# Row maxima for 256 queries at a time, and score banks of two key tiles by 256 queries

## The chip, the cores and the metric

The kernel runs on all eight NeuronCores of one Trainium2 chip, four cores on each of two dies. Every core works on two of the sixteen images and exchanges nothing with the others. The metric is device microseconds of the slowest core.

## What is computed

The input is `x`, 16 images of 96 channels by 32 x 32 pixels (1024 tokens). Two blocks follow each other, each with a group normalisation ahead of it:

```python
x = x + _L0_conv_ref(_gn(x), w_qkv, w_proj, b_proj)
x = x + _L1_conv_ref(_gn(x), gate_w, gate_b, w1, b1, w2, b2)
```

The first block is self-attention over the 1024 tokens of an image, with 8 heads of 12 dimensions:

```python
attn = jnp.einsum('bhnd,bhmd->bhnm', q, k) * SCALE
attn = jax.nn.softmax(attn, axis=-1)
out = jnp.einsum('bhnm,bhmd->bhnd', attn, v)
```

followed by a 96 x 96 projection with a bias. The second is a mixture of four experts (96 to 96 to 96 with a ReLU between), of which every token weighs its best two, with `softmax` weights of its own.

## The kernel before

**Units.** A core's attention is cut into eight units: image b (2), half of the queries (512 of 1024), group g of four heads (2). A unit has two passes over the keys. The *search* computes the scores with the queries as stationary tile (128 queries by 512 keys a bank), and VectorE takes the maximum of each row (L1433, one `tensor_reduce` for each bank, 4 tiles x 2 key halves x 4 heads = 32 for a unit). The *attention* computes the scores again, turned over (128 keys by 512 queries a bank, `score_t`, L839), with the negated maximum as two more rows of the contraction, so that ScalarE can take `exp` straight from PSUM (L1122) into `probs`. The *products* (`prob_v`, L869) multiply `probs` by V, four heads side by side in column groups of 32, 256 queries at a time, and accumulate in one bank, ACC.

**Row groups.** A head has 64 rows of the contraction (48 terms and 2 rows of the maximum are used). Heads j = 0 and j = 2 lie on partitions 0 to 63, j = 1 and j = 3 on 64 to 127 (`lane(j)`). A search or score matmul thus uses one half of the array's rows, and two of different halves can run side by side.

**Slots.** TensorE's order is written out by hand in slots. `UNIT` is 8, `ALL` is 64. The search of units 1 to 7 takes the slots 8 to 63, four banks in each (unit 0 is searched in a prologue of eight groups, `search_group`, in another way). The attention runs `LEAD` = 11 slots behind: slots 11 to 74, in each one tile of 128 keys for four heads. So slots 8 to 10 hold search alone, with warm-up matmuls (`keep_warm`, L645) between, slots 11 to 63 hold both, and slots 64 to 74 attention alone. The order inside a slot with both is:

```python
SLOT_ORDER = (("search", 0), ("score", 1), ("score", 0), ("search", 1), ("products", 0), ("rest", 0),
              ("search", 2), ("score", 3), ("score", 2), ("search", 3), ("products", 1))
```

The products of a slot are those of the key tile before. "rest" are single jobs, set down by slot in `misc_jobs`: V of an image (L697), the projections of the second image's queries and keys (`second`, L707), the output projections (`proj`, L721), the gate (L747), the hidden layer of image 0 in the last slots (`hidden`, L754), and `max`.

**The way of the maxima.** When a unit's search is over, VectorE negates its 16 columns and splits them in two parts (`negate`, L1260 to L1263), TensorE transposes them (`max_`, L713), ScalarE copies them into `mparts` (L1041), and SyncE's queue (SPq) writes them into the rows of `Qs` with two DMAs (`place_max`, L453). Unit u is searched in slots 8u to 8u+7, its `max` stands in slot 8u+8, and its attention begins in slot 8u+11.

**Banks.** The search and the single jobs share a ring of four PSUM banks, the scores rotate over three, so that a score tile waits for the `exp` of the third before it.

**Start.** SP stores the terms of keys and queries in DRAM (L430, L432, L436) and loads them back spread over the partitions (`load_terms`, L443); slot 8 waits for the keys of group 1. `place_max(0)` stands behind these loads in SP's queue. Image 0 is normalised by VectorE (first half, L1242) and ScalarE (second half, L1094), image 1 by ScalarE in slot 8 (L1130). The prologue's groups need the terms of head pair 1 (`BOTH_PAIRS` = 8 pieces of `FIRST`) from group 4 on.

**End.** After slot 74 come the last products, the last half's denominators, its projection, statistics, normalisation, gate and experts. VectorE finds the flags of the chosen experts of image 0 (`gate_flags`, L1343 to L1353) behind the last slots. `spread_to` (L765) spreads the tokens' weights over the channels, four plain f32 matmuls a half.

## Time and profile before

| | before |
|---|---|
| median of 3 runs | 259.88 us (258.97 to 260.48) |
| the profiled execution | 259.83 us |
| its span, slowest core (core 0) | 258.0 us |
| spans of the eight cores | 253.6 to 258.0 us |
| TensorE busy | 240.6 us, 93% of the span |
| VectorE busy | 203.2 us, 79% |
| ScalarE busy | 173.2 us, 67% |

All times of rows are microseconds from the span's start on core 0, unless a row says otherwise. PE is TensorE's matmuls, PEld its weight loads, DVE VectorE, ACT ScalarE, POOL GpSimd, SPq the queue of SyncE. A matmul record that follows a change of the tile shape begins with its weight load, and its end is modelled, so records overlap and their starts are what is to be compared. 1.83 us of the execution lie outside the span.

### The profile page before, as it was taken

How to read it: one execution, taken by the hardware profiler on the slowest of the kernel's cores; microseconds unless marked ns; L12 is line 12 of the kernel's file. 1: busy time of each engine (PE TensorE's matmuls, PEld its weight loads, DVE VectorE, ACT ScalarE, POOL GpSimd, SP SyncE). 2: the span in 40 equal slices, each digit the busy share in tenths (PEclk: the TensorE clock that was granted, in tenths of full speed). 3: DMA queues.
4: the chain of work that ended last, by engine and by line, in shares of the span. 5: the costliest groups of instructions: out<-in, count | busy, mean ns of one | idle time of the engine just before them, and what ended most of it. 6: DMA issues, size and time to landing. Idle time of an engine off the chain costs nothing.

```text
span 258.0 us, 4796 instructions; the slowest of 8 cores (253.6 to 258.0 us)
## 1 busy us (share of the span) xinstructions
PE 240.6 (93%) x1818; PEld 97.6 (38%) x1823; DVE 203.2 (79%) x439; ACT 173.2 (67%) x339; POOL 29.4 (11%) x29
## 2 busy tenths in 40 slices
PE   5899979998999989999999999999998999999991
PEld 1333432333344333333343333334334433346461
DVE  5798758989888988998999998999993253627762
ACT  2277630787888888886888887787986677702620
POOL 0799000011010010010000020000001000000300
PEclk9999977999999999999999999999999999999999
DMA  5426724500860369154000010000001000000202
GB/s 132 92 46 149 146 45 145 122 3 2 283 127 0 107 144 146 44 176 93 3 3 5 3 44 3 1 4 2 5 3 46 0 0 3 0 3 1 61 12 62
DMA packets 9038, 14.60 MB, mean 57 GB/s; under 512 B 2760, under 2 KB 3976, under 8 KB 9008
## 3 DMA queue, kind: packets, MB, share of 16 engines
q1 hardware_dynamic: 8672, 14.11, 22.7%
q8 instruction: 16, 0.26, 0.4%
q10 hardware_dynamic: 336, 0.11, 0.2%
q14 instruction: 14, 0.11, 0.2%
HBM read 7.34 MB, written 6.60 MB: 54 GB/s over the span
## 4 chain that ended last, share of the span: by engine, by line
PE 54%; DVE 30%; DMA 5%; SPq 4%; issue 2%; ACT 2%; ACTq 0%; DVEq 0%
DVE hm L1433 25%; PE ps L869 14%; PE ps L853 10%; PE ps L839 7%; PE ps L788 4%; PE ps L645 3%; DMA Ks<-k_terms 3%; PE ps L754 2%; DMA place<-in_ident 2%; PE ps L945 2%; PE ps L707 2%; SPq L432 2%; PE ps L721 2%; PE ps L765 2%; PE ps L747 1%
## 5 line engine op out<-in xcount | busy, mean ns | idle before, releaser
L1122 ACT ACTIVATE probs<-ps 128x512 f32<-128x512 f32 x256 | 137.7, 598 | 34.7 <-PE ps L839 31.9
L1433 DVE TENSOR_REDUCE hm<-ps 128x1 f32<-128x512 f32 x224 | 138.0, 684 | 12.3 <-PE ps L853 12.1
L853 PE MATMUL ps<-Ks,Qs 64*128 64x512 f32 x224 | 83.9, 463 | 3.2 <-DMA Ks<-k_terms 1.9
L839 PE MATMUL ps<-Qs,Ks 64*128 64x512 f32 x256 | 85.3, 445 | 1.5 <-DVE hm L1433 1.2
L869 PE MATMUL ps<-probs,V 128*32 128x256 f32 x1024 | 79.3, 390 | 1.3 <-ACT acc_sb L1070 1.2
L853 PEld LDWEIGHTS ps<-Ks,Qs 64*128 64x128 f32 x224 | 34.3, 188 | 51.3 <-DVE hm L1433 32.1
L869 PEld LDWEIGHTS ps<-probs,V 128*32 128x32 f32 x1024 | 21.4, 108 | 44.4 <-issue 22.2
L839 PEld LDWEIGHTS ps<-Qs,Ks 64*128 64x128 f32 x256 | 34.3, 184 | 8.4 <-ACT probs L1122 5.6
L645 PE MATMUL ps<-warm 128*128 128x512 bf16 x54 | 18.2, 446 | 2.2 <-DVE eps L1488 1.6
L1550 POOL TENSOR_TENSOR on<-acc_sb,den 128x512 f32<-128x512 f32 x3 | 3.9, 1284 | 97.1 <-DMA den<-r_scratch 97.1
L1568 POOL TENSOR_TENSOR split<-on,split 128x512 f32<-128x512 f32 x4 | 5.1, 1268 | 66.6 <-ACT split L1036 66.6
L1313 DVE TENSOR_SCALAR split<-ps,b_sb 128x512 f32<-128x512 f32 x6 | 4.5, 751 | 9.4 <-PE ps L754 9.4
L1249 DVE CUSTOM_DVE_ANT_0 raise_by<-ps,raise_by 128x512 f32<-128x512 f32 x16 | 10.4, 684 | 1.7 <-ACT raise_by L1080 1.7
L645 PEld LDWEIGHTS ps<-warm 128*128 128x128 bf16 x59 | 5.0, 109 | 11.7 <-issue 6.9
L1080 ACT ACTIVATE raise_by<-ps 128x512 f32<-128x512 f32 x16 | 8.7, 598 | 0.3 <-PE ps L682 0.3
L1091 ACT CAST probs<-ps 128x512 fp32r<-128x512 f32 x8 | 4.7, 585 | 5.0 <-PE ps L670 5.0
L1588 POOL TENSOR_TENSOR res<-res,X 96x512 f32<-96x512 f32 x2 | 2.5, 1260 | 40.0 <-DVE res L1373 40.0
L670 PE MATMUL ps<-xn,w_first_sb 97*128 97x512 f32 x12 | 6.5, 633 | 0.4 <-DVE xn L1242 0.4
L754 PE MATMUL ps<-xn,w_sb 96*128 96x512 f32 x12 | 6.8, 644 | 0.0
L1576 POOL MEMSET Qs<- 128x1024 f32 (+2 forms) x3 | 6.2, 2088 | 0.0
L788 PE MATMUL ps<-probs,w_sb 128*96 128x256 f32 (+1 forms) x18 | 6.0, 462 | 0.0
L788 PE MATMUL ps<-split,w_sb 128*96 128x512 f32 x12 | 6.0, 608 | 0.0
(130 smaller groups left out, 176.6 us busy)
## 6 DMA issues: line engine op xcount, KB each, us to landing
Qs<-q_terms SPq DMA_DIRECT2D x14, 192.0 KB, 3.9
q_terms<-split SPq DMA_DIRECT2D x3, 896.0 KB, 5.1
Ks<-k_terms SPq DMA_DIRECT2D x6, 384.0 KB, 6.9
k_terms<-split SPq DMA_DIRECT2D x2, 448.0 KB, 3.9
k_terms<-split SPq DMA_DIRECT2D x4, 224.0 KB, 4.5
X<-in_x SPq DMA_DIRECT2D x4, 192.0 KB, 4.3
den<-r_scratch SPq DMA_DIRECT2D x3, 256.0 KB
out<-res SPq DMA_DIRECT2D x3, 192.0 KB, 2.1
```

The costliest lines, as they stand in the source:

```text
L645: pe.matmul(ps[:, bank, :], warm[:, 0:P], warm[:, P:], start=True, stop=True)
L670: mm = pe.matmul(ps[:, bank, :], w_first_sb[:, 0 if what == "q" else 1, pair, :], moving, start=True, stop=True)
L754: pe.matmul(ps[:, MISC, :], w1_sb[:, blk * P:(blk + 1) * P], xn[0:C, 0, half * HALF:(half + 1) * HALF], start=True, stop=True).then_inc(mi ...
L788: mm = pe.matmul(ps[0:C, Y_BANKS[n // BLK + last], cols], w2_sb[:, blk, :], hdn[b][:, blk, half * HALF + cols.start:half * HALF + cols.sto ...
L839: pe.matmul(ps[:, bank, :], Ks[r, b, g, j // 2, kt * P:(kt + 1) * P], Qs[r, b, half, g, j // 2, :], start=True, stop=True).then_inc(st_rea ...
L853: pe.matmul(ps[:, bank, :], queries, Ks[r, b, g, pair, kh * HALF:(kh + 1) * HALF], start=True, stop=True).then_inc(mx_ready, 1)
L869: mm = pe.matmul(ps[VW * j:VW * (j + 1), ACC, cols], V[b][:, kt, HG * g + j, :], probs[:, a % PROB_BUFS, j, cols], start=a % HSTEPS == 0 a ...
L1080: nc.scalar.activation(raise_by[:, r % RAISE_BUFS], ps[:, bank, :], ACT.Relu).then_inc(raised_by, 1)
L1122: nc.scalar.activation(probs[:, a % PROB_BUFS, i, :], ps[:, SCORE_BANKS[n], :], ACT.Exp, scale=SCALE).then_inc(exp_done, 1)
L1249: nc.vector.tensor_tensor_reduce(out=raise_by[:, r % RAISE_BUFS], in0=ps[:, bank, :], in1=raise_by[:, r % RAISE_BUFS], scale=1.0, scalar=L ...
L1433: nc.vector.tensor_reduce(hm[u % 2][:, j, pair, qt, kh:kh + 1], ps[:, bank_of("search", n), :], AX.X, ALU.max).then_inc(max_done, 1)
L1576: ins = nc.gpsimd.memset(units.bitcast(F32), 0.0)
```

## The change

The maxima are handed over for 256 queries instead of 512: 16 quarters (`NSUBS`) in place of 8 units, each searched in four slots. A score bank holds two key tiles by 256 queries in place of one by 512; a slot computes the same number of scores. `LEAD` becomes 8, so that slots 8 to 63 hold search and attention, and slots 64 to 71 attention alone. In the diff's core:

```diff
-LEAD = 11
+LEAD = 8
-MAXIMA = tuple((u, 0, QT, UNIT * u) for u in range(NUNITS))
+QUARTERS = 2
+TILES = QT // QUARTERS
+QCOLS = TILES * P
+SUB = UNIT // QUARTERS
+NSUBS = QUARTERS * NUNITS
+GROUP_ORDER = ((0, 0), (0, 1), (0, 2), (1, 0), (1, 1), (0, 3), (1, 2), (1, 3))
-SLOT_ORDER = (("search", 0), ("score", 1), ("score", 0), ("search", 1), ("products", 0), ("rest", 0),
-              ("search", 2), ("score", 3), ("score", 2), ("search", 3), ("products", 1))
+SLOT_ORDER = (("search", 0), ("scores", (1, 0)), ("search", 1), ("products", 0), ("rest", 0),
+              ("search", 2), ("scores", (3, 2)), ("search", 3), ("products", 1))
...
-    for m in range(len(MAXIMA)):
-        put(steps_end(m), "max", m)
+    put(UNIT - 1, "max", 0)
+    for m in range(1, NSUBS):
+        put(steps_end(m) + 1, "max", m)
...
                 for j in range(2):
                     r = lane(j) + TERM_ROWS
-                    sp.dma_start(Qs[r:r + PARTS, b, half, g].bitcast(F32).rearrange("c p n -> c (p n)"),
-                                 mparts[MR * j:MR * (j + 1), :]).then_inc(mrow_in[m % 2], 16)
+                    for pair in range(HP):
+                        rows = (HP * j + pair) * MR // HP
+                        sp.dma_start(Qs[r:r + PARTS, b, half, g, pair, cols].bitcast(F32),
+                                     mparts[rows:rows + MR // HP, :]).then_inc(mrow_in[m % 2], 16)
...
-                    pe.matmul(ps[:, bank, :], Ks[r, b, g, j // 2, kt * P:(kt + 1) * P], Qs[r, b, half, g, j // 2, :],
-                              start=True, stop=True).then_inc(st_ready, 1)
+                    for part in range(2):
+                        kt = 2 * (a % SUB) + part
+                        for j in heads:
...
+                            mm = pe.matmul(ps[:, bank, part * QCOLS:(part + 1) * QCOLS],
+                                           Ks[r, b, g, j // 2, kt * P:(kt + 1) * P], Qs[r, b, half, g, j // 2, cols],
+                                           start=True, stop=True)
+                            if part == 1:
+                                mm.then_inc(st_ready, 1)
```

`prob_v` keeps its two parts of four matmuls by 256 queries; they are now two key tiles for the same queries. Other edits go with it:

- `negate` works on 8 columns instead of 16 and comes 16 times; `negate(0)` follows group 4 of the prologue, and `max` 0 stands behind group 6. Later ones stand one slot further behind the search's end than before (slot 4m+5 for quarter m, whose attention begins in slot 4m+8).
- The prologue's groups come in `GROUP_ORDER`, so head pair 1 is needed from group 3 on. V of image 0 is computed after the groups and in slot 8.
- Image 0's first half is normalised by ScalarE and its second by VectorE, image 1 by GpSimd after its memsets.
- `scale` is split in two float32r parts and `one_row_sb` copied to float32r by ScalarE, so that `spread_to` has one matmul instruction for each of its four tiles instead of two. One more weight DMA loads the second copy of `one_row`.
- The output projections stand 7 slots behind `acc_slot` instead of 8, the gate in slot 64, the six hidden blocks in slots 66 to 71, the turning of the weights behind slot 71, and `gate_flags(0)` in slot 71, directly behind the last hidden block.

## Rows read from the trace of the kernel before

**Rows 1.** Spans and granted clocks of cores: us, mean clock
```profile
core 0: 258.0 us, clock 0.986
...
core 2: 253.6 us, clock 1.000
```
**Rows 2.** Windows, core 0: length, busy us (instructions) by engine, PEclk, DMA share
```profile
35.87:45.22 9.35, 9.35 (x29) 2.76 (x30) 6.67 (x11) 1.40 (x2) 0.00 (x0) 0.66 0.31 100
45.22:194.00 148.78, 143.34 (x1293) 55.12 (x1292) 138.84 (x247) 122.21 (x235) 7.65 (x6) 1.00 0.23 57
194.00:226.50 32.50, 32.01 (x279) 13.20 (x282) 13.07 (x48) 23.19 (x48) 1.28 (x1) 1.00 0.03 10
```
**Rows 3.** Timeline, PE, slots with both: start, us, engine, line
```profile
70.52 0.49 PE L853 MATMUL ps<-Ks,Qs 64*128 64x512 f32 x1
70.52 0.72 PE L839 MATMUL ps<-Qs,Ks 64*128 64x512 f32 x2
70.86 0.39 PE L853 MATMUL ps<-Ks,Qs 64*128 64x512 f32 x1
71.18 0.64 PE L869 MATMUL ps<-probs,V 128*32 128x256 f32 x8
71.75 0.49 PE L853 MATMUL ps<-Ks,Qs 64*128 64x512 f32 x1
```
**Rows 4.** Timeline, PEld, the same half slot
```profile
70.52 0.29 PEld L839 LDWEIGHTS ps<-Qs,Ks 64*128 64x128 f32 x2
70.63 0.19 PEld L853 LDWEIGHTS ps<-Ks,Qs 64*128 64x128 f32 x1
```
**Rows 5.** Chain that ended last: start, us, engine, line
```profile
132.27 14.44 DVE hm L1433 x24
...
198.70 1.88 PE ps L747 x16
200.58 0.66 PE ps L839 x4
201.24 1.00 PE ps L869 x16
202.24 1.06 PE ps L754 x2
203.30 0.66 PE ps L839 x4
```
**Rows 6.** Timeline, PE, slot 11, the first with scores
```profile
45.56 0.62 PE L853 MATMUL ps<-Ks,Qs 64*128 64x512 f32 x2
45.79 0.39 PE L839 MATMUL ps<-Qs,Ks 64*128 64x512 f32 x1
46.49 0.50 PE L839 MATMUL ps<-Qs,Ks 64*128 64x512 f32 x1 [0.31 <-ACT probs L1122]
46.50 0.75 PE L853 MATMUL ps<-Ks,Qs 64*128 64x512 f32 x2
```
**Rows 7.** Timeline, slot 8 and the jobs ahead of it
```profile
33.20 0.81 PE L645 MATMUL ps<-warm 128*128 128x512 bf16 x3
...
35.87 0.79 PE L853 MATMUL ps<-Ks,Qs 64*128 64x512 f32 x2 [1.86 <-DMA Ks<-k_terms]
```
**Rows 8.** Timeline, ACT, end of the prologue: the last two raises of `raise_by`
```profile
32.10 1.08 ACT L1080 ACTIVATE raise_by<-ps 128x512 f32<-128x512 f32 x2 [0.26 <-PE ps L682]
```
**Rows 9.** DMA issues of SPq by line: ns min/median/max, first and last start
```profile
L453 SPq DMA_DIRECT2D Qs<-mparts x16: 610/639/755, 38.2 to 197.5; - x16
L443 SPq DMA_DIRECT2D Qs<-q_terms x14: 309/430/1202, 26.1 to 116.4; - x14
```
**Rows 10.** DMA issues of the page: KB each, median us to landing
```profile
out<-res SPq DMA_DIRECT2D x3, 192.0 KB, 2.1
...
Ks<-ones SPq DMA_DIRECT2D x4, 24.0 KB, 2.9
```
**Rows 11.** Timeline, PE, the transpose of unit 1's maxima and the search behind it
```profile
61.71 0.28 PE L713 MATMUL ps<-identity,negm_parts 128*32 128x128 f32 x1 [1.05 <-DVE negm_parts L1263]
61.92 0.50 PE L853 MATMUL ps<-Ks,Qs 64*128 64x512 f32 x1
```
**Rows 12.** Waits in slots 11 to 63: who waited, total us, times, longest
```profile
PEld ps L853 <- DVE hm L1433: 30.0, 68, 0.8
...
PE ps L869 <- ACT acc_sb L1070: 1.2, 3, 0.7
PE ps L853 <- DVE X L1287: 1.0, 2, 0.5
```
**Rows 13.** Timeline, DVE, flags of image 0 and the first step behind them
```profile
221.55 0.19 DVE L1343 TENSOR_TENSOR sel<-ge,top 128x32 f32<-128x32 f32 x1
...
224.92 0.21 DVE L1349 TENSOR_REDUCE pres<-sel 128x4 f32<-128x32 f32 x1
228.42 0.36 DVE L1300 RECIPROCAL den_t<-ps 128x32 f32<-128x32 f32 x1 [3.28 <-PE ps L729]
```
**Rows 14.** Chain, the last part of the span
```profile
247.59 0.46 PE ps L799 x4
...
248.98 1.04 PE ps L765 x8
```

More of the change, by code:

```diff
@@ L104, in share, with negated_after @@
 def share(t):
-    return max(m for m, (_, _, _, first) in enumerate(MAXIMA) if first <= t)
+    return t // SUB
 def steps_end(m):
-    _, _, tiles, first = MAXIMA[m]
-    return first + tiles * UNIT // QT
+    return (m + 1) * SUB
+def negated_after(m):
+    return 2 * FIRST_QUARTER if m == 0 else SHARED + HG * SUB * (m - 1)
 def attended(slot):
@@ L248, in search_place @@
 def search_place(t, i):
[L250 to L252 removed]
+    pair, tile = divmod(t % SUB, TILES)
+    return pair, i % 2, tile, i // 2
 def attention_mixture_kernel(nc, x, x_rest, wqk, wv, wp, gw, gb, w1, b1, w2, b2, b2_tiles, ident, gavg, spread_den,
@@ L446, in place_max @@
             def place_max(m):
-                u, tile, tiles, _ = MAXIMA[m]
-                b, half, g = unit(u)
+                b, half, g, quarter = part_of(m)
+                cols = slice(quarter * QCOLS, (quarter + 1) * QCOLS)
                 sp.wait_ge(misc_out, number["max", m] + 1)
@@ L630, in turn @@
                         ring_free(job)
-                    elif job == ("max", NUNITS - 1):
+                    elif job == ("gate", 0):
                         left_by(last_in_ring(MISC))
@@ L674, in search_group @@
                 def search_group(k):
-                    pair, qt = divmod(k, QT)
-                    if qt == 0:
+                    pair, qt = GROUP_ORDER[k]
+                    if pair not in [before for before, _ in GROUP_ORDER[:k]]:
                         pe.wait_ge(first_out, (ONE_PAIR, BOTH_PAIRS)[pair])
@@ L842, in score_m @@
                 def score_m(t, i):
-                    b, half, g = unit(share(t))
-                    pair, j, qt, kh = search_place(t, i)
+                    b, half, g, quarter = part_of(share(t))
+                    pair, j, tile, kh = search_place(t, i)
+                    qt = quarter * TILES + tile
                     n = searched(t) + i
@@ L911, in run_pass @@
                             score_m(slot, i)
-                            if a is None and i % 2:
-                                keep_warm(2 + i // 2, SC + i // 2)
-                        if what == "score" and a is not None:
-                            score_t(a, i)
+                        if what == "scores":
+                            score_pair(a, i)
                         if what == "warm" and not any(job[0] == "hidden" for job in jobs.get(slot, ())):
+                            if slot == ALL:
+                                left_by(last_in_ring(WARM_BANK))
                             keep_warm(i, WARM_BANK)
@@ L921, in run_pass @@
                             do_jobs(slot)
+                do_jobs(SLOTS - 0.5)
                 keep_warm(3, WARM_BANK)
-                for part in range(2):
-                    prob_v(ALL - 1, part)
+                prob_v(ALL - 1, 2)
                 done, spreads = 0, 0
```

228 lines of the change are left out of this document (128 added, 100 removed).

## The prediction

> **What bounds the kernel now.** I read the spans of the cores first [rows 1]. Core 0 is the slowest with 258.0 us and is the one to cost; its neighbour core 2 needs 253.6, and the difference lies ahead of slot 11, where core 0 waits 1.86 us for keys [rows 7] and then runs for a while at the lower clock (mean 0.66 between 35.87 and 45.22 [rows 2]). Then the windows by stage [rows 2]. Slots 8 to 10, with search alone, take 9.35 us; slots 11 to 63, with both, take 148.78 us (2.81 each); slots 64 to 74 and the last products take 32.50 us. In the long stage TensorE is busy 143.34 of 148.78 us and VectorE 138.84. So two engines are nearly full there, and the timeline must say which one sets the pace. Half a slot goes from 70.52 to 71.75 [rows 3]: 0.66 us for two searches and two scores, 0.57 us for the products, 1.235 us together and 2.47 us a slot. VectorE's four reductions take 4 x 14.44/24 = 2.41 us a slot [rows 5]. **TensorE sets the pace by a narrow margin**, and VectorE follows with 0.06 us to spare, so that each extra job on VectorE shows up as a wait. ScalarE, busy 122.21 us, is no bound.
>
> Adding up the stage: 53 slots of 2.47 us less one pair of products that slot 11 lacks (1.14) are 129.7 us. The single jobs (four `second`, two parts of V, six `max`, two `proj`, one mean) are about 10 us at 1.06 us for a 512-column f32 job like the hidden one [rows 5] and 0.21 for a transpose, from its start to that of the next search [rows 11]. That leaves some 9 us of real waiting, of which 1.2 and 1.0 us are named for the ACC bank and the projection's add [rows 12], and the rest is mostly search matmuls waiting for VectorE to leave a bank (the 30.0 us in that row are waits of weight loads, most of which run beside matmuls).
>
> **The inside of half a slot.** This is where I expect the change to be decided. The row groups' pair (search on rows 0 to 63, score on 64 to 127) begins at 70.52, the next pair at 70.86, the products at 71.18. The second pair's load starts at 70.63, when the first has its weights [rows 4]; so one load costs 0.11 us and the later one is hidden. In slot 11 two pairs follow each other at 45.56 and 45.79 [rows 6], so a pair of 512 columns takes 0.23 us once its weights are there. From this: 0.11 (load) + 0.23 + 0.23, and about 0.1 us until the products, in another tile shape, start: 0.66.
>
> **Part 1: two key tiles by 256 queries.** A half slot now has six matmuls in the order search (low rows, 512 columns), score (high, 256), score (low, 256), score (high, 256), score (low, 256), search (high, 512). Each half of the array still streams 1024 columns. But if matmuls begin in program order, the third can't begin before the low rows have ended the 512-column search, and the fourth waits behind it, though the high rows have been free for 0.11 us. The starts become 0.11, 0.34, 0.46 and the last search ends at 0.69 instead of 0.57: **+0.12 us a half slot**, 0.25 us a slot. That order holds is suggested by slot 11: a score waits for ScalarE until 46.49, and the search behind it, on the other rows, starts at 46.50 [rows 6]; a bank could have held it too, so this is no proof. Weight loads double from four to eight for the scores. At 0.105 us each in a run of sixteen gate loads (the 1.88 us less one load and the drain, by 16 [rows 5]), a load is as long as a 256-column matmul, and on two row groups it should just hide. From below the extra is 0.02 us a half slot (lanes pack perfectly, only one more start gap), from above 0.23 (each further pair shows its load: two times 0.11). I take 0.12, nearest to the row of slot 11. The Trainium skill (TensorE: Matmul & The Clock Gate, "Step-by-step: what each phase is for") says that loads are pulled ahead but matmuls stay in program order; by that rule the extra is the 0.12, and the rows leave it open.
>
> 53 slots x 0.25 = **+13.2 us**; in slots 8 to 10, counted below, 0.75. In the slots with attention alone the lanes alternate evenly, and I add 0.04 us each, 0.3 us in all.
>
> **Part 2: the start.** Slot 8's search still waits for the keys, at 35.9 us. I leave it there: ScalarE's earlier first half may bring 0.3 us, the reordered groups cost VectorE and TensorE about 1 us in the prologue, which had 1.86 us of room on this core [rows 7]. But now scores stand in slot 8, and they need the first quarter's rows. The transpose is early enough; its copy on ScalarE, though, stands behind the last two raises, which end at 33.2 [rows 8], 0.6 later with the delayed groups: 34.0. SP then issues four DMAs where it issued two. One took 0.64 us, a load of terms 0.43 at the median [rows 9]: 1.7 to 2.6 us. A transfer lands 2.1 to 2.9 us after its issue [rows 10]. So the rows are there at 37.8 to 39.5; I take **38.3**. TensorE stands for some 2 us after the slot's first search. Then slots 8 to 10 with 2.72 us each, less the missing products (1.14), plus V's second part (1.06) and a transpose (0.21), are 8.3 us: slot 11 starts at 46.6 instead of 45.22, +1.4. Core 0's wait of 1.86 us before slot 8 was followed by the lower clock, mean 0.66 over 9.35 us [rows 2], one third of it lost, 3.2 us. Before, TensorE filled that stage with warm-ups, and VectorE's work hid much of the loss; now the work is TensorE's own. Bounds 0 and 3.3 us; I take 2.3. Part 2: **+3.7 us**, bounds +0.9 and +5.9.
>
> **Part 3: the maxima's way.** Seven more transposes before slot 64: 7 x 0.21 = +1.5 us on TensorE. They stand a slot later, so the wait of 1.05 us for VectorE [rows 11] goes. Eight more `negate` of three linked steps cost VectorE some 5 us, hidden under part 1's slack of 0.31 us a slot; without it they would be late one by one. The DMAs of a quarter are issued 2.5 slots (6 us) ahead of need and take at most 2.6 + 2.9: hidden, with 0.5 us to spare. The stores that SP has to pass at slot 17 need only `second_low` and start as soon as SP gets to them; no wait there. One more projection ahead of slot 64 adds 1.0 us. Part 3: **+2.5 us**.
>
> **Part 4: waits given back.** With 0.31 us of slack a slot VectorE catches up after each extra job. Of the 9 us of waiting I keep 4 (ACC handed over three times, the projection's add, a mean) and give back **-5 us**; bounds -1 and -7.
>
> **Part 5: the slots behind the search.** Three of eleven fall away. A slot with a hidden block takes 0.66 + 1.00 + 1.06 = 2.72 us, one with warm-ups about 2.3 [rows 5]; gate and six hidden blocks stay, so the three that go are of the second kind, and the moved projection takes 1.0 us with it: -7.9. Back come 0.3 us (part 1) and a wait of 0.6 us of the turning for VectorE's last hidden block. **-7.0 us.** `gate_flags(0)` now starts 0.75 us after the last hidden block and takes 3.6 us (221.55 to 225.13), while TensorE has 4.3 to 4.5 us of work before VectorE is needed for the denominators; before it had 3.28 us to spare [rows 13]. Hidden, barely; 1 us if it isn't.
>
> **Part 6: the end.** Each `spread_to` of 1.04 us loses about 0.4. The first two are filled up by three more warm-ups. Of the last two, one is given back, since the longer chain of `scale` delays the flags and the count at 247.59 by 0.4 us [rows 14]. 0 us; below by 0.8.
>
> **The sum** on the profiled execution: 259.83 + 13.2 + 3.7 + 2.5 - 5.0 - 7.0 = 267.2 us. It differs from the median 259.88 by 0.05, so it stands for the median too: **267.2 us, 2.8% slower**. The three slots saved are paid back twice over by the pairs. Its own range, with the bounds of parts 2 and 4 (not all at once): 262 to 272.
>
> **Rivals.** *The row groups are independent.* If a matmul of the free rows goes ahead, part 1 costs 0.02 us a half slot: 2 us, and part 4's waits stay. Then 259.83 + 2 + 0.7 to 3.0 (start) + 2.5 - 0 to 2 - 7.0 = 256.0 to 261.0, and with a lane packing that costs nothing 254: middle **257.8**, faster by 0.8%. For it: pairs do run side by side [rows 3]. Against: slot 11 [rows 6]. It decides if the extra is under 0.03 us a half slot. The Trainium skill (TensorEngine Tiling (Array Packing), "Key Properties") says that tiles operate independently, with loads and matmuls in parallel; by that alone this rival would hold.
> *The loads don't hide.* 0.23 us a half slot gives 106 x 0.11 = 11.7 us more: **279**. Against: the load at 70.63 does start under a matmul [rows 4].
> *The change doesn't start its attention earlier.* If the first rows come at 41 or later, the attention gains nothing at the start. With cheap pairs that ends near 260, within the uncertainty; with dear ones it is the forecast's upper end.
>
> **How the numbers follow.** Forecast's case 0.56, independent row groups 0.28, loads not hidden 0.08, late rows with cheap pairs 0.08. What a measurement can tell from no change is 0.5%, 1.3 us: 258.6 to 261.2. The second case lies below that with 0.22 of its 0.28; its other 0.06 and the last case's 0.08 are no change. Faster 0.22, same 0.14, slower 0.64. The range 256 to 272 leaves out the third case and the ends of the others.
>
> **What would show it.** Right: half slots of about 1.36 us in the timeline, with starts of the four pairs of scores at 0.23 and 0.12 us after each other; VectorE waiting for TensorE in every slot; the first score at about 38 us behind a wait for a DMA of `mparts`; slot 64 near 208 us, and 25 to 26 us from there to the last products. Wrong: half slots at 1.24 (row groups independent) or 1.46 (loads seen), a first `exp` after 41 us, or a wait on the rows at every fourth slot.

## The result, and the profile after

The changed kernel takes 271.62 us (median of 4 runs, 269.43 to 277.87) beside 259.89 us for the kernel before. The ratio is 1.042, with a 95% interval of 1.032 to 1.051: 4.2% slower. The forecast was 267.2 us, with a range of 256 to 272. Its sign holds and the time lies in the range, but the largest term of its sum, +13.2 us for the pairs of half a slot, is not there at all. Another loss, the TensorE clock in the opening, stands in its place, so that the agreement is luck. Medians and ranges here count every run; ratios leave out those in which one die, or the slowest core, lies clearly above the rest, and where too few are left no ratio is given.

The spans of the cores of the changed kernel, with the granted clock. The profiled run is the longest of the four, and its worst cores are longer than those of the others; in the shortest run the cores lie between 260.0 us (clock 0.983) and 267.6 us (clock 0.938), so the same picture holds there with smaller numbers:

```profile
core 0: 262.8 us, clock 0.963
core 1: 260.9 us, clock 0.974
...
core 3: 276.0 us, clock 0.900
```

Before, the eight spans were 253.6 to 258.0 us [rows 1]. The middle core of all runs (median over cores and runs) went from 255.6 us (the seven runs of the kernel before that stand beside e1) to 263.9 us. So there are two things to explain: what every core pays, and what the slowest pays on top.

The page of the changed kernel shows core 3: busy time, the granted clock in 40 slices of 6.9 us, and the three big groups of TensorE (busy us, mean ns, idle before):

```profile
PE 256.0 (93%) x2055; PEld 126.9 (46%) x2055; DVE 208.1 (75%) x467; ACT 175.1 (63%) x347; POOL 32.4 (12%) x30
...
PEclk9955555569999999999999999999999979999997
...
L889 PE MATMUL ps<-Ks,Qs 64*128 64x512 f32 x224 | 88.2, 460 | 4.0 <-DVE X L1327 2.2
L871 PE MATMUL ps<-Qs,Ks 64*128 64x256 f32 x512 | 90.8, 314 | 0.3 <-DVE hm L1480 0.3
L910 PE MATMUL ps<-probs,V 128*32 128x256 f32 x1024 | 81.6, 397 | 0.6 <-ACT acc_sb L1109 0.6
```

TensorE's busy share is the same 93% as before, which says nothing here: at half the clock a matmul is busy twice as long. The row of the clock is the one to read. From the third slice to the eighth, some 14 to 55 us, core 3 runs at half speed, the lower of the two levels (1.2 GHz against 2.4).

**Half a slot did not grow.** The timeline of core 0 of the changed kernel, TensorE, one half slot of the long stage (start, us, line):

```profile
51.09 0.50 PE L889 MATMUL ps<-Ks,Qs 64*128 64x512 f32 x1
51.10 0.62 PE L871 MATMUL ps<-Qs,Ks 64*128 64x256 f32 x3
51.44 0.39 PE L889 MATMUL ps<-Ks,Qs 64*128 64x512 f32 x1
51.56 0.28 PE L871 MATMUL ps<-Qs,Ks 64*128 64x256 f32 x1
51.77 0.64 PE L910 MATMUL ps<-probs,V 128*32 128x256 f32 x8
52.34 0.50 PE L889 MATMUL ps<-Ks,Qs 64*128 64x512 f32 x1
```

From 51.09 to 52.34 are 1.25 us, where it was 1.235 [rows 3] and I had written 1.36. The order of starts gives the reason. The search of the high rows is the last of the six in the program, behind the last score of the low rows; yet it starts at 51.44 and that score at 51.56. A matmul for free rows overtakes one that waits for the other rows.

**Where the time went, by stage.** Windows of core 0 (length, busy us by engine, then the granted clock, the DMA share and GB/s): two of the opening, slot 12 to slot 64, and slot 64 to the last products. Below them the same view for core 3, two windows of its opening:

```profile
24.00:36.00 12.00, 11.38 (x26) 3.72 (x25) 8.27 (x26) 6.27 (x13) 2.55 (x2) 0.57 0.54 107
...
40.00:52.00 12.00, 11.48 (x86) 6.76 (x90) 7.42 (x12) 7.49 (x16) 0.00 (x0) 0.72 0.14 42
54.82:204.95 150.13, 145.23 (x1492) 76.81 (x1489) 138.70 (x261) 121.36 (x239) 8.95 (x7) 1.00 0.22 59
204.95:230.20 25.25, 23.84 (x228) 11.89 (x229) 9.97 (x37) 16.86 (x35) 0.00 (x0) 1.00 0.01 2
```

```profile
12.00:24.00 12.00, 11.46 (x22) 3.47 (x22) 5.73 (x15) 4.17 (x8) 11.88 (x11) 0.53 0.18 37
...
48.00:60.00 12.00, 11.95 (x60) 7.02 (x60) 5.15 (x8) 5.68 (x13) 0.00 (x0) 0.50 0.00 1
```

I mark the opening's end by the first job `second` in slot 12, the start of slot 64 by its main group of scores, and the last products.

| | before, core 0 | after, core 0 | after, core 3 |
|---|---|---|---|
| `second` in slot 12 | 48.62 | 54.82 | 65.96 |
| slot 12 to slot 64 | 145.39 | 150.13 | 150.2 |
| slot 64 to the last products | 31.41 | 25.25 | |
| last products to the end | 32.6 | 32.6 | |
| span | 258.0 | 262.8 | 276.0 |

Core 0 loses 6.2 us in the opening and 4.7 in the stage and gains 6.2 in the slots behind the search: 4.8 us in all. Core 3 loses 17.3 us in the opening alone, and there the metric is decided.

**Three stops in the opening.** The clock fell behind three places at which TensorE stood, though not on every core that stood there. The first is group 3 of the prologue. It now needs the keys of head pair 1, since `GROUP_ORDER` has (1, 0) there. Core 0, TensorE:

```profile
23.10 0.51 PE L706 MATMUL ps<-Kd,Qs 64*128 64x512 f32 x2 [1.46 <-DVE Kd L1318]
...
26.34 2.07 PE L694 MATMUL ps<-xn,w_first_sb 97*128 97x512 f32 x2
```

TensorE waits 1.46 us for VectorE's split; at 26.34 the two matmuls of a projection take 2.07 us, where the pair at 23.76 took 1.13. The window from 24 to 36 has a clock of 0.57. Before it was 0.98 there on this core. All eight cores wait 1.46 us at this place. Cores 2, 3 and 5 were at the lower level already, cores 0, 4, 6 and 7 fell to it by 26 us, and core 1 kept 1.00 from 24 to 36 us:

```profile
22.41 0.50 PE L706 MATMUL ps<-Kd,Qs 64*128 64x512 f32 x2 [1.46 <-DVE Kd L1318]
```

The second is the one foretold, the first quarter's rows in slot 8. The same core, SP's queue and TensorE:

```profile
36.65 2.74 SPq L475 DMA_DIRECT2D Qs<-mparts  x4
36.77 1.10 PE L723 MATMUL ps<-wv_sb,xn 96*128 96x96 f32 x8 [1.13 <-ACT mparts L1080]
...
38.66 0.49 PE L889 MATMUL ps<-Ks,Qs 64*128 64x512 f32 x1
...
40.47 0.50 PE L871 MATMUL ps<-Qs,Ks 64*128 64x256 f32 x4 [1.31 <-DMA Qs<-mparts]
```

The four DMAs take 2.74 us to issue and the first scores start at 40.47, after one search and a wait of 1.31 us. TensorE had already stood 1.13 us for ScalarE's copy into `mparts`, ahead of V of image 0 at 36.77 (1.03 us on core 1), a wait that the prediction has no term for. The window behind has a clock of 0.72. Core 1, which had no fall before 36 us, waits 1.35 us at the same place and also has 0.72 from 36 to 48; it is the core with the smallest span, 260.9 us.

The third is at the very start, on core 3, between GpSimd and VectorE:

```profile
8.48 2.34 DVE L1282 TENSOR_SCALAR xn<-X,sc,bi 96x512 f32<-96x512 f32 x1
...
8.50 2.52 POOL L1643 COPY w_first_sb<-wqk_sb 96x192 f32<-96x192 f32 x2 [8.05 <-DMA wqk_sb<-in_wqk]
...
11.54 2.67 PE L694 MATMUL ps<-xn,w_first_sb 97*128 97x512 f32 x4 [1.78 <-POOL w_heads_sb L1648]
...
13.65 1.26 POOL L1608 TENSOR_TENSOR xd<-xn 97x512 f32<-97x512 f32 x1
```

GpSimd's copies of the weights begin 0.02 us behind VectorE's normalisation and take 2.52 us; TensorE waits 1.78 us for them at 11.54. From 12 to 60 us the clock is 0.50 to 0.53 on this core. Cores 2 and 5 show the same start, with waits of 1.61 and 1.09 us for these copies. Each of the three then waits once more for GpSimd, for `xd` (the record at 13.65), by 0.54 to 1.33 us. On core 5 the clock falls only behind this second wait, between 15 and 16 us.

**The slots behind the search** went nearly as forecast, -6.2 us where -7.0 stood. VectorE's flags of image 0 and the step behind them, core 0:

```profile
229.12 0.18 DVE L1383 TENSOR_TENSOR sel<-ge,top 128x32 f32<-128x32 f32 x1
...
232.47 0.21 DVE L1389 TENSOR_REDUCE pres<-sel 128x4 f32<-128x32 f32 x1
233.35 0.36 DVE L1340 RECIPROCAL den_t<-ps 128x32 f32<-128x32 f32 x1 [0.67 <-PE ps L755]
```

The flags end at 232.68 and the denominators come 0.67 us later, so they are hidden, barely; before, 3.28 us were left [rows 13].

### The profile page after: what moved, and what is told of

Read it like the earlier page. It is cut to its first block, busy times and chain, and to the rows that moved or that the text cites. A ratio compares the mean times of both kernels' runs of the same rounds, so it can differ in the third digit from the quotient of the medians.

```text
span 276.0 us, 5396 instructions; the slowest of 8 cores (260.9 to 276.0 us)
## 1 busy us (share of the span) xinstructions
PE 256.0 (93%) x2055; PEld 126.9 (46%) x2055; DVE 208.1 (75%) x467; ACT 175.1 (63%) x347; POOL 32.4 (12%) x30
## 4 chain that ended last, share of the span: by engine, by line
PE 74%; DVE 15%; DMA 2%; POOL 2%; issue 2%; ACT 2%; ACTq 0%; POOLq 0%
PE ps L910 22%; PE ps L889 15%; PE ps L871 10%; DVE hm L1480 8%; PE ps L694 4%; PE ps L816 3%; PE ps L669 2%; DMA wqk_sb<-in_wqk 2%; PE ps L780 2%; PE ps L723 2%; PE ps L706 2%; PE ps L733 2%; PE ps L747 1%; PE ps L773 1%; PE ps L739 1%
## 5 line engine op out<-in xcount | busy, mean ns | idle before, releaser
L889 PE MATMUL ps<-Ks,Qs 64*128 64x512 f32 x224 | 88.2, 460 | 4.0 <-DVE X L1327 2.2
L871 PE MATMUL ps<-Qs,Ks 64*128 64x256 f32 x512 | 90.8, 314 | 0.3 <-DVE hm L1480 0.3
L889 PEld LDWEIGHTS ps<-Ks,Qs 64*128 64x128 f32 x224 | 42.5, 190 | 48.9 <-DVE hm L1480 28.8
L871 PEld LDWEIGHTS ps<-Qs,Ks 64*128 64x128 f32 x512 | 60.3, 191 | 6.4 <-ACT probs L1162 4.0
L669 PE MATMUL ps<-warm 128*128 128x512 bf16 x43 | 15.4, 490 | 2.4 <-DVE eps L1535 1.6
L694 PE MATMUL ps<-xn,w_first_sb 97*128 97x512 f32 x12 | 11.0, 1027 | 1.8 <-POOL w_heads_sb L1648 1.8
L706 PEld LDWEIGHTS ps<-Kd,Qs 64*128 64x128 f32 x16 | 2.3, 284 | 12.8 <-issue 8.2
L706 PE MATMUL ps<-Kd,Qs 64*128 64x512 f32 x16 | 6.4, 791 | 1.5 <-DVE Kd L1318 1.5
L723 PE MATMUL ps<-wv_sb,xn 96*128 96x96 f32 x32 | 6.3, 358 | 1.0 <-ACT mparts L1080 1.0
L723 PEld LDWEIGHTS ps<-wv_sb,xn 96*128 96x128 f32 x32 | 5.5, 259 | 2.8 <-issue 2.8
```

Of the source, the lines that this page charges most:

```text
L669: pe.matmul(ps[:, bank, :], warm[:, 0:P], warm[:, P:], start=True, stop=True)
L694: mm = pe.matmul(ps[:, bank, :], w_first_sb[:, 0 if what == "q" else 1, pair, :], moving, start=True, stop=True)
L706: pe.matmul(ps[:, DIFFER_BANKS[j], :], Qs[r, 0, 0, 0, pair, qt * P:(qt + 1) * P], Kd[r, pair, :], start=True, stop=True).then_inc(differ, 1)
L723: mm = pe.matmul(ps[:, bank_of("v", b, i), k * C:(k + 1) * C], xn[0:C, b, kt * P:(kt + 1) * P], wv_sb[:], start=True, stop=True)
L871: mm = pe.matmul(ps[:, bank, part * QCOLS:(part + 1) * QCOLS], Ks[r, b, g, j // 2, kt * P:(kt + 1) * P], Qs[r, b, half, g, j // 2, cols], ...
L889: pe.matmul(ps[:, bank, :], queries, Ks[r, b, g, pair, kh * HALF:(kh + 1) * HALF], start=True, stop=True).then_inc(mx_ready, 1)
```

## Experiments

### e1: the pair alone, in the kernel before

Each score bank is filled by two matmuls of 256 queries, heads alternating, for the same key tile. Everything else is the kernel before.

```diff
-                    pe.matmul(ps[:, bank, :], Ks[r, b, g, j // 2, kt * P:(kt + 1) * P], Qs[r, b, half, g, j // 2, :],
-                              start=True, stop=True).then_inc(st_ready, 1)
+                    cols = slice(part * HALF // 2, (part + 1) * HALF // 2)
+                    mm = pe.matmul(ps[:, bank, cols], Ks[r, b, g, j // 2, kt * P:(kt + 1) * P],
+                                   Qs[r, b, half, g, j // 2, cols], start=True, stop=True)
+                    if part == 1:
+                        mm.then_inc(st_ready, 1)
```

> The kernel before, with each score bank filled by two matmuls of 256 queries instead of one of 512 (same weights, loaded twice), the heads alternating as in the change; nothing else. Theory A (the row groups run independently, loads hide): a half slot stays at 1.24 us, the time at 260 us. Theory B (the prediction's: matmuls begin in program order, 0.12 us more a half slot): half slots of 1.36 us and 53 x 0.25 = 13 us more, 273 us.

Measured: 271.25 us (269.41 to 271.96), ratio 1.043 (1.036 to 1.051). The time alone looks like a proof of my theory, 11.4 us for the pairs. The spans of the cores say otherwise, and so does the half slot on core 4:

```profile
core 2: 270.1 us, clock 0.921
...
core 4: 253.7 us, clock 0.996
```

```profile
70.53 0.61 PE L849 MATMUL ps<-Qs,Ks 64*128 64x256 f32 x3
70.87 0.39 PE L865 MATMUL ps<-Ks,Qs 64*128 64x512 f32 x1
70.98 0.28 PE L849 MATMUL ps<-Qs,Ks 64*128 64x256 f32 x1
71.19 0.64 PE L881 MATMUL ps<-probs,V 128*32 128x256 f32 x8
71.76 0.49 PE L865 MATMUL ps<-Ks,Qs 64*128 64x512 f32 x1
```

1.23 us a half slot, and seven cores between 253.7 and 257.7 us, as before. The whole loss is one core at clock 0.921. Its start, with GpSimd's copy 0.18 us behind VectorE's normalisation, and its window from 12 to 24 us:

```profile
8.15 1.93 DVE L1254 TENSOR_SCALAR xn<-X,sc,bi 96x512 f32<-96x512 f32 x1
...
8.33 2.12 POOL L1610 COPY w_heads_sb<-wqk_sb 96x192 f32<-96x192 f32 x1
...
10.51 1.98 PE L670 MATMUL ps<-xn,w_first_sb 97*128 97x512 f32 x4 [1.09 <-POOL w_heads_sb L1610]
...
13.94 1.12 PE L670 MATMUL ps<-xd,w_first_sb 97*128 97x512 f32 x2 [1.33 <-POOL xd L1573]
```

```profile
12.00:24.00 12.00, 10.67 (x24) 3.09 (x22) 7.34 (x16) 5.35 (x10) 11.88 (x12) 0.66 0.36 83
```

Here too the clock falls behind the second wait: it is 1.00 up to 15 us and 0.50 from 16 us on.

Each of the four runs has one or two such cores, mostly others than the time before, with 267.6 to 270.1 us and a clock of 0.921 to 0.929. In the kernel before, the copies on core 2 started at 7.33 and 7.62 and took 0.34 and 0.52 us, ahead of the normalisation at 8.38. The kernel before isn't free of such cores: of its 50 runs on record beside e1, e5, e9 and e11 two have one (267.9 us at clock 0.930 and 266.7 us at 0.932), where e1 has one or two in each of its four.

### e2: the two halves of the array one after the other

In the changed kernel a half slot's matmuls now come as three of the low rows, then three of the high rows, so that program order would cost most.

```diff
-                    for part in range(2):
-                        kt = 2 * (a % SUB) + part
-                        for j in heads:
+                    for j in heads:
+                        for part in range(2):
+                            kt = 2 * (a % SUB) + part
```

with the heads of `SLOT_ORDER` turned round as (0, 1) and (2, 3).

> The changed kernel with the six matmuls of a half slot in an order that is the worst for program order: first the three of the low rows (search, score, score), then the three of the high rows. Theory A: the high rows' matmuls overtake, the half slot stays near 1.24 us if all six are within reach. Theory B: the high rows wait for the low ones, two times 0.45 us in a row, a half slot of about 1.67 us and some 45 us more over the stage.

Measured: one run, 274.83 us; every core 266.6 to 273.0 us, the middle one 271.3 against the changed kernel's 263.9. A half slot in which the high rows start 0.17 us behind the low ones, core 4:

```profile
103.30 0.50 PE L889 MATMUL ps<-Ks,Qs 64*128 64x512 f32 x1
103.47 0.57 PE L871 MATMUL ps<-Qs,Ks 64*128 64x256 f32 x4
103.81 0.39 PE L889 MATMUL ps<-Ks,Qs 64*128 64x512 f32 x1
104.13 0.64 PE L910 MATMUL ps<-probs,V 128*32 128x256 f32 x8
104.70 0.50 PE L889 MATMUL ps<-Ks,Qs 64*128 64x512 f32 x1
```

1.40 us, and in the half slot before it 1.25. Over the stage most of the half slots take 1.24 to 1.49 us (a few waits make longer ones, as in the changed kernel), in the mean 0.1 us more than in the changed kernel; in strict order none would be under 1.67. So the high rows' matmuls do go past the low rows' queue, but not always at once. Whether their reach is limited or they wait for a bank that ScalarE has yet to leave, no run here tells. This is the nearest to my step that any run shows, and the kernel's alternating order avoids it. The Trainium skill (TensorE: Matmul & The Clock Gate, "Step-by-step: what each phase is for") says that only loads are pulled ahead and that matmuls stay in program order. By that rule e1's half slot would be 1.36 and e2's 1.67 us; the traces have 1.23 and 1.24 to 1.49, and the measurement decides. The Trainium skill (TensorEngine Tiling (Array Packing), "Key Properties") says that tiles operate independently, and that is what e1 shows.

### e3 and e4: two parts undone in the changed kernel

e3 restores the old order of the prologue's groups:

```diff
-GROUP_ORDER = ((0, 0), (0, 1), (0, 2), (1, 0), (1, 1), (0, 3), (1, 2), (1, 3))
+GROUP_ORDER = ((0, 0), (0, 1), (0, 2), (0, 3), (1, 0), (1, 1), (1, 2), (1, 3))
```

> The changed kernel with the prologue's eight groups in the order of before (pair 0, then pair 1), so that group 3 needs no terms of pair 1. Theory A1 (TensorE's stop of 1.46 us ahead of group 3 lets the clock fall, and the prologue then runs at half speed): no fall between 20 and 36 us, first score some 3 us earlier, time 3 to 6 us below the change's 271.6. Rival (the fall comes from elsewhere, the order is neutral): within 1.5 us of 271.6, clock low from 24 us on as before.

e4 gives image 0's first half back to VectorE and the second to ScalarE:

```diff
-                nc.scalar.activation(xn[0:C, 0, 0:HALF], X[:, 0, 0:HALF], ACT.Identity, bias=bi[:, 0:1],
-                                     scale=sc[:, 0:1]).then_inc(xn_first[0], 1)
+                nc.scalar.activation(xn[0:C, 0, HALF:N], X[:, 0, HALF:N], ACT.Identity, bias=bi[:, 0:1],
+                                     scale=sc[:, 0:1]).then_inc(xn_first[1], 1)
...
-                normalise(0, 1).then_inc(xn_first[1], 1)
+                normalise(0, 0).then_inc(xn_first[0], 1)
```

> The changed kernel with image 0's first half normalised by VectorE again and the second by ScalarE. Theory A2 (ScalarE's earlier first half ends the warm-ups early and TensorE then stops for the weights that GpSimd spreads, which lets the clock fall at 12 us on some cores): no core falls before 20 us, the slowest core 4 to 8 us faster than the change's where such a core set the time. Rival (late weights are chance and have nothing to do with the order): some cores still fall at 12 us, time near 271.6.

e3: 265.9 us (264.7 to 286.8), ratio 1.024 (1.015 to 1.033), and the middle core falls from 263.9 to 260.3 us. No core's clock falls between 12 and 36 us. The fall in slot 8 remains on five of eight cores. One that has it, core 5, its window and the wait ahead of it:

```profile
36.00:48.00 12.00, 11.24 (x67) 6.78 (x68) 5.84 (x9) 6.22 (x13) 0.00 (x0) 0.57 0.04 13
```

```profile
36.70 0.50 PE L871 MATMUL ps<-Qs,Ks 64*128 64x256 f32 x4 [1.54 <-DMA Qs<-mparts]
```

So the reordered groups, which I had put at 1 us hidden in VectorE's room, cost the middle core 3.7 us, mostly by way of the clock: with the stops filled the two orders lie 0.4 us apart (e7 and e8 below, middle cores 259.9 and 259.5 us).

e4: 270.56 us (267.86 to 285.25), with no ratio, so I read its trace alone. Two cores, 1 and 7, still wait for GpSimd at the start, 1.09 and 1.33 us as on core 2 of e1, and the falls at 24 to 36 us remain on four cores. But no core falls before 24 us, those two neither, as the theory that blames the swap had it. e3 has such a core too, core 4, with longer waits and its clock at 1.00 from 12 to 24 us:

```profile
11.18 1.98 PE L694 MATMUL ps<-xn,w_first_sb 97*128 97x512 f32 x4 [1.61 <-POOL w_heads_sb L1648]
...
14.62 1.12 PE L694 MATMUL ps<-xd,w_first_sb 97*128 97x512 f32 x2 [1.34 <-POOL xd L1608]
```

So the swap of the halves is not needed for the stop at the start (e4) nor for the fall behind it (e1). Whether it makes either more frequent, one trace can't say. And the same two waits are followed by the lower clock on some cores and not on others.

### e5 and e10: is it the clock? The pair with warm-ups at the start, and the control

e5 is e1 with ten instead of five warm-up matmuls ahead of the first projection and four more ahead of the projection of `xd`, the difference of the image's halves. e10 is the kernel before with the same warm-ups and nothing else.

```diff
                 pe.wait_ge(gn_out, 1)
-                keep_warm(5, MXB)
+                keep_warm(10, MXB)
...
                     if n == FIRST.index(("kd", 0, 0)):
+                        keep_warm(4, MXB)
                         pe.wait_ge(xd_ready, 1)
```

> The kernel before with split score matmuls as in e1_split_before, and with warm-up matmuls over TensorE's first stops (ten instead of five once the scales are there, four more ahead of the first matmul of the keys' difference). Theory A (the split costs nothing; its 271 us came from one core whose clock fell at 12 us, where TensorE waited for GpSimd's spread weights): no core falls at 12 us, 259 to 261 us, at most 1 us of it for the fillers. Rival (the split itself costs 11 us): 270 us again.

> The kernel before with the warm-ups at the start alone that e5 has (10 instead of 5 after the normalisation's coefficients, 4 ahead of the duplicates of the keys). Control for e5 and e8. If the warm-ups are free and the kernel before seldom loses its clock at the start: 259.5 to 260.3 us, ratio 1.000, and e5's 260.3 is the price of the split pairs at nothing. If the kernel before loses something there too, it gets faster, to 258 to 259 us, and the split pairs of e5 cost 1 to 2 us after all (106 half slots by 0.01 to 0.02 us).

e5: 260.27 us (10 runs), ratio 1.001 (0.998 to 1.005). e10: 260.39 us (10 runs), ratio 1.002 (0.999 to 1.005). The 11 us of e1 are gone without a change to the pairs, and none of the ten runs has a core like e1's. The warm-ups aren't free: the middle core has 256.4 us in e5 and 256.6 in e10, where the kernel before on the same chips has 255.4 to 255.5, as more of them stand in the start than fit into its waits; but the slowest core, which is the metric, gains nothing and loses nothing by them in e10. The two traces also settle the pairs' price better than the times can. From the job `second` in slot 12 to the transpose in slot 64, e5 takes 147.20 to 147.31 us on the seven cores read, and e10 147.59 to 147.64 on seven. **The pairs of 256 columns make the stage 0.4 us shorter**, where I had them at +13.2.

### e6 to e8: the stops of the changed kernel filled

e6 puts six warm-ups ahead of group 3 and seven ahead of the first score. e7 adds those at the start that e5 has. e8 has the old group order, the seven in slot 8 and those at the start. The two new places:

```diff
+                    if k == 3:
+                        pe.wait_ge(first_out, 6)
+                        keep_warm(6, FIRST_BANKS[8 % 3])
...
+                        if m == 0:
+                            keep_warm(7, SC)
                         pe.wait_ge(mrow_in[m % 2], MAX_IN * (m // 2 + 1))
```

> The changed kernel with six warm-ups ahead of group 3 and seven in slot 8, where TensorE waits for the maxima's rows; the start is left as it is. Theory (each of the two stops lets the clock fall, at 24 and at 40 us): both falls gone, time 259 to 262 us unless a core falls at 12 us, then up to 270. Rival (clock falls whatever is put there): as the change, 270 us.

> The changed kernel with warm-ups over all three stops: the start (ten, and four), group 3 (six), slot 8 (seven). Theory: no core below full clock, all eight spans within 3 us, 258 to 261 us: then the lead of eight slots itself is worth nothing to within 1%, and the loss of the change was the clock. Rival (the later slots cost more, too): 263 us or more at full clock.

> As e7_warm_all, but with the old order of the groups instead of warm-ups ahead of group 3. Theory: the stop of 1.46 us itself is gone, not only its clock, so up to 1 us faster than e7_warm_all if VectorE's chain to the first quarter allows it: 257 to 260 us.

e6: 268.38 us (262.86 to 276.05), with no ratio, as expected where a core falls at the start (up to 270; 259 to 262 where none does); in its trace six cores have 257.2 to 259.3 us at clocks of 0.987 and more, while core 1, which lost its clock at the start, has 266.2. e7: 266.06 us, ratio 1.026 (1.017 to 1.035), where 258 to 261 was expected; most cores at 258.3 to 260.5, but core 1 was at the lower clock from 31 to 42 us all the same, with no wait of TensorE over 0.3 us in the 3 us before, so filling the three stops doesn't catch every fall. e8: 263.23 us, ratio 1.019 (1.009 to 1.028), in the trace all cores 257.7 to 260.9; expected were 257 to 260. **Of the 4.2% some 2.3 were the clock**, with the 0.4 us of the groups' order. The fillers and the old order took away its falls up to slot 12 but for two of some 3 us (core 7 at 8 to 12 us, core 5 at 33 to 37), and 8.4 of the 11.7 us went with them.

What is left is paid at full clock. Core 2 of e8 (257.7 us, clock 0.997) beside core 2 of before (253.6, clock 1.000): slot 12's `second` at 49.55 against 44.35, +5.2; from there to slot 64 150.20 against 145.38, +4.8; from there to the end 57.95 against 63.87, -5.9. The sum is the difference of the spans, 4.1 us. Of the 5.2 a part is my warm-ups' own: the median over cores of slot 12's `second` is 49.4 us in e8, 46.7 in e10 and 44.75 in the kernel before, so with the same start the change costs 2.7; and the three cores of e3 that kept their clock without warm-ups have 47.6 to 48.7, about 3.3 more than before. The last runs went for these two losses, the opening and the stage.

### e9 and e11: the first rows sooner

e9 is e8 with the first quarter's four DMAs shared: two on SP's queue, two on ScalarE's.

```diff
-                for j in range(2):
+                for j in range(1 if m == 0 else 2):
...
                     nc.scalar.copy(mparts[:], ps[0:2 * MR, bank_of("max", m), 0:P]).then_inc(misc_out, 1)
+                    if m == 0:
+                        act.wait_ge(misc_out, number["max", 0] + 1)
+                        r = lane(1) + TERM_ROWS
+                        for pair in range(HP):
+                            rows = (HP + pair) * MR // HP
+                            nc.scalar.dma_start(Qs[r:r + PARTS, 0, 0, 0, pair, 0:QCOLS].bitcast(F32),
+                                                mparts[rows:rows + MR // HP, :]).then_inc(mrow_in[0], 16)
```

> The changed kernel with the old group order, the warm-ups of e8, and the first quarter's rows issued half by SP's queue (two DMAs) and half by ScalarE's (two DMAs) behind the copy into mparts; nothing else. In e8's undisturbed core 2 the first score stands at 37.72 us and slot 12 at 49.55. Theory A (SP's four issues in a row, 0.6 to 0.75 us each, set the first score): the last of four issues comes 1.2 to 1.4 us earlier, so the first score stands at about 36.5, slot 12 at about 48.4, slot 64 about 1 us earlier, and the time is 262 us against e8's 263.2. Rival B (the transfers themselves or TensorE's own work set slot 12, as TensorE has 12 us of work there in any case): the first score moves by less than 0.5 us, the time stays at 263 to 264.

Measured: 263.21 us, ratio 1.014 (1.007 to 1.021); the first score at 37.2 to 39.1 us, as in e8. That decides nothing: my seven warm-ups last until 37.45 on core 3, and the score followed at 37.38. e11 has three of them and is otherwise the same.

> e9 (first quarter's rows issued by SP's and ScalarE's queues together) with three warm-ups ahead of the first score in place of seven. In e9 the seven lasted until 37.45 us on core 3 and the first score followed at 37.38, so they and not the rows set it. Theory A (the rows could be there sooner): first score at 36.6 to 36.9 on cores whose first search is at 35.3, slot 12 0.5 to 0.8 us earlier than e9's (49.0 to 50.9), time 262.5 to 263. Theory B (the transfers land no sooner than 37.2 whatever queue issues them): first score unchanged at 37.2 or later with a wait for the DMA into Qs, and perhaps the lower clock again behind it, as TensorE stands some 1 us: time 263 to 265.

e11: 262.51 us (9 runs, 261.13 to 267.75), ratio 1.007 (1.003 to 1.012). The first search and the first scores of its core 3:

```profile
35.12 0.50 PE L892 MATMUL ps<-Ks,Qs 64*128 64x512 f32 x1 [0.52 <-DMA Ks<-k_terms]
...
36.30 0.51 PE L874 MATMUL ps<-Qs,Ks 64*128 64x256 f32 x4
```

The scores stand 1.18 us behind the search, where e8 has 2.05 (35.67 and 37.72 on core 2), and slot 12 comes at 48.15 us on this core against 49.21 in e9 (medians over cores 49.1 and 49.5). The middle core is 258.4 us against e8's 259.5. Theory A holds for the rows. But four of the nine runs, the profiled one among them, have one core at 264.2 to 266.0 us and a clock of 0.955 to 0.958. In the trace it is core 1, at the lower clock from 33 to 50 us, where core 5 of e8 is back at 37; whether the shorter filling keeps it down was not tried. Not all of the gain is the second queue's: without any warm-ups in slot 8 and with one queue, the scores of e3 stand 1.8 us behind the search on its core 0 (34.24 and 36.04), so that 0.6 us go to the shared issue and up to 0.3 to the shorter filling.

### e12: the projections away from the quarters' ends

e8 with the output projections two slots later.

```diff
-PROJ = 7
+PROJ = 9
```

> e8 with the output projections two slots later (9 behind acc_slot in place of 7; the third falls into slot 65). In e8's core 2 the search behind each of the projections in slots 31 and 47 waits 1.1 us for VectorE's add, where the kernel before waits 0.5 (its projections stand 8 slots behind its acc_slot, in slots 35 and 51, away from a quarter's end). Theory A (the add meets the negation of a quarter's maxima, which VectorE has in slots 32 and 48): the two waits fall to about 0.5 us, from slot 12 to 64 1.2 us less and 1.0 to 1.6 less for the third projection that leaves the stage, which the tail gives back by 1.1; time 262 us. Theory B (VectorE is late by its eight further negations wherever the projection stands): the waits stay at 1.1, only the projection changes sides, time 263 to 264.

Measured: 260.99 us (10 runs), ratio 1.007 (1.004 to 1.010) against e8's 1.019 (1.009 to 1.028), 1 us better than the 262 expected. The search behind the first projection in e8, in e12, and in the kernel before, each on core 2:

```profile
109.01 0.50 PE L892 MATMUL ps<-Ks,Qs 64*128 64x512 f32 x1 [1.11 <-DVE X L1330]
```

```profile
113.62 0.50 PE L892 MATMUL ps<-Ks,Qs 64*128 64x512 f32 x1 [0.49 <-DVE X L1330]
```

```profile
114.10 0.50 PE L853 MATMUL ps<-Ks,Qs 64*128 64x512 f32 x1 [0.51 <-DVE X L1287]
```

The wait is back at its old size. In the changed kernel the projection stands in the last slot of a quarter, and VectorE's add of 0.68 us falls together with the quarter's negation; each projection there costs 0.6 us more than it must. The middle core has 257.6 us, the best of all variants of the change: 2.1 us behind the kernel before and 1.0 behind e10, which has the same start. e11's and e12's edits were not run together; e11 moved the middle core by 1.1 us, so together they might bring it to 256.5 us, an estimate: e10's 256.6, and still 1 us behind the kernel before. No run shows that any variant beats it.

## Why the prediction was right and wrong

**Part 1, the pairs (+13.2): wrong, and it carried the sum.** The step that failed is "if matmuls begin in program order, the third can't begin before the low rows have ended the 512-column search". They do not wait: 51.44 ahead of 51.56 in the changed kernel, 1.23 us a half slot in e1, 0.4 us less for the whole stage in e5 against e10. The row on which I leaned, slot 11 with a search at 46.50 behind a score at 46.49 [rows 6], fits a wait for a bank as well, as I wrote; yet I let it decide between 0.02 and 0.12. The second doubt of that part, whether twice the loads hide, is settled too: they do.

**Part 2, the start (+3.7, bounds 0.9 and 5.9): the mechanism right, the term mis-sized.** The path was as described: ScalarE's copy behind the raises, four DMAs in a row, a transfer. The first score, expected at 38.3 us, came at 36.8 on core 1, where nothing ahead was slow, and at 40.5 on core 0. The price of the clock was the failure, and the wait of 1.13 us ahead of V was not in the sum. I took 2.3 us for one stop; the runs have three stops, and two of them I had covered with "room" (group 3, "1.86 us of room on this core") or had not looked at (GpSimd's copies). The opening costs core 0 6.2 us, core 3 17.3. The row of core 0's wait alone [rows 2] could not show this price, as much of the work behind it was warm-ups.

A part of the term came from the core I chose. Core 0 of before had lost 4.4 us to its own stop; the undisturbed core 2 reaches slot 12 at 44.35 and not at 48.62. Measured from such cores the change costs some 3 us in the opening with no clock lost (e3, e8 against e10), where I had 1.4.

**Part 3, the maxima's way (+2.5): right in its parts.** A half slot with a transpose takes 1.44 to 1.45 us where a plain one takes 1.24 (e8, core 2), 0.21 us as taken; there are thirteen in the stage against six. No score waits for a quarter's rows after the first. One more projection stands ahead of slot 64.

**Part 4, waits given back (-5): wrong with part 1.** Without longer half slots VectorE has the old 0.06 us of slack, so nothing came back. The stage is 4.8 us longer at full clock: 2.5 by part 3, less 0.4 for the pairs, and a remainder of 2.7 which I put down to VectorE being late. Of this e12 shows 1.2 us, two adds at 1.1 us where there were two at 0.5; the rest is argued. I had noted that the eight negations "would be late one by one" without the slack; the case arrived, and the projections' place made it dearer.

**Part 5 (-7.0): right but for 0.8.** 31.4 us became 25.3, -6.2. The wait of the turning for the last hidden block, 0.94 us, is 0.3 more than I had, and the flags are hidden with 0.67 us to spare. **Part 6 (0): right**, 32.6 us from the last products to the end in both.

**The rivals.** Row groups are independent, so the second case is the true one in its mechanism; but its 257.8 us rested on a start of +0.7 to +3.0 and on unchanged waits. (Its terms add up to 260.3 at the upper end, not 261.0.) With the measured parts at full clock the same sum is about +3 + 4.8 - 5.9, or +2, where it had -2. Its number fails by the start and the waits, and the forecast's sign holds for a reason that is not its own. It had 13.2 us for pairs that cost nothing. Against that it had 2.3 us for a clock whose stops, once filled, give back 8.4 (e8), and -5 us of waits where 2.7 were added. These errors cancel in large part, and that the time came to lie in the range is luck.

**Open.** Why GpSimd's copies and VectorE's normalisation meet so much more often in e1 and in the changed kernel than in the kernel before (two of 50 runs with a core as slow), I can't say; e1 has no edit near the start at all. Nor does a wait's length tell whether the clock falls behind it: 1.46 us at group 3 left core 1 at 1.00, and 1.61 and 1.34 us at the start left core 4 of e3 there. The fillers show that the stops matter; what else is needed for a fall is open. For the other runs of e1 there are only spans and clocks, so that the same stop was behind their slow core is inferred, not shown. Single falls later in the stage (0.91 at 140 to 160 us on core 0 of e8) were not studied.

## What to carry to other kernels

Treat the row groups of TensorE as queues of their own: cost a half slot by the longest half, and keep the matmuls of the halves alternating in the program, as three of one half in a row made a half slot 0.1 us longer in the mean (e2). Where a change puts real work in the place of warm-ups, list every wait of TensorE over 1 us on all eight cores, not on the slowest alone, and give each the price of the lower clock behind it as a risk, since the slowest of eight cores sets the time and not every such wait is followed by a fall; warm-up matmuls ahead of such waits took 8 of 12 us back here, nearly all the clock's share (e8). And when an engine has less than 0.1 us of slack in a slot, its side jobs must not fall in the same slot: moving one job by two slots was worth 2 us (e12 against e8).

## What was not expected of the hardware

- A matmul on free rows starts ahead of an earlier one in the program whose rows are taken (51.44 against 51.56 us), but not always at once: most half slots of e2 take 1.24 to 1.49 us.
- Waits of 1.3 to 1.8 us in the opening were often, not always, followed by the lower clock: 1.46 us on core 0 with 0.57 from 24 to 36 us, 1.31 us with 0.72 from 40 to 52, and on core 3 1.78 us with 0.50 to 0.53 from 12 to 60 us, though TensorE was busy 11.95 of the last 12 us of that. After 1.46 us on core 1, and after 1.61 and 1.34 us on core 4 of e3, it stayed at 1.00.
- GpSimd's two copies of 96 x 192 take 0.63 us when they start ahead of VectorE's 96 x 512 `tensor_scalar` (e1, core 2: 7.76 us) and 2.52 us when they start with it (changed kernel, core 3). The Trainium skill (GPSIMD Engine Reference, "1. Specifications") says that GpSimd's SBUF interfaces are shared with VectorE; these rows agree.
